# Second layer norm's rows behind the last maxima and the residual sum, and seven unread products in the drain

### What is the reference?

```python
h = neighborhood_attention(layer_norm(x, ln1_g, ln1_b), w_qkv, b_qkv, rpb, w_proj, b_proj, nh, k)
x = x + h
y = layer_norm(x, ln2_g, ln2_b)
y = jax.nn.gelu(y @ w1 + b1, approximate=False) @ w2 + b2
return x + y
```

### What was edited?

VectorE: in turn 8 the first chunk's normalised rows move from before the last maxima (`biased(5)`) to behind it, and all three chunks' rows move behind `residual(1)`. GpSimd: the row that adds the second MLP bias to `x_sb` waits until three chunks are normed, for each of the first three chunks. TensorE: in turn 9 (`ln2` there is the turn of the last `bo`), `keep_clock` issues three products before the first `attend`, one before the second sums, and three before the last projection. `keep_clock` exists before; each of its products has 128 rows of weights and 512 columns, goes to a scores bank, and is not read.

```diff
             for c in range(CHUNKS):
-                pool.wait_ge(s_l2, c + 1)
+                pool.wait_ge(s_l2, max(c + 1, CHUNKS - 1))
...
                 turned(bo, 4)
                 project(0)
                 sums(0)
+                if ln2:
+                    keep_clock(3)
                 attend(bo, 3, p)
                 if ln2:
                     transposes(0, V_LN2G, s_l2t, s_l2e, s_l2)
...
                 scores(3)
                 turned(bs, 1)
+                if ln2:
+                    keep_clock(1)
                 sums(1)
...
                 turned(bs, 3)
+                if ln2:
+                    keep_clock(3)
                 output(1)
                 attend(bs, 2, 1 - p)
...
                 if ln2:
                     inverse_roots(0, CHUNKS - 1, 3)
+                biased(5)
+                residual(1)
+                if ln2:
                     normed(0, x_sb, s_l2)
-                biased(5)
-                if ln2:
                     normed(1, x_sb, s_l2)
                     normed(2, x_sb, s_l2)
-                residual(1)
```

### What does the profiler show before the change?

One profiled execution on the slowest core, in us unless ns is written; L12 is line 12 of the kernel. 1 busy time (PEld: TensorE's weight loads), 2 busy tenths in 40 slices (PEclk: granted clock), 3 DMA queues, 4 the chain that ended last, 5 costly groups with the idle time before them and its releaser, 6 DMA issues.

```text
span 257.9 us, 7929 instructions
## 1 busy us (share of the span) xinstructions
PE 227.0 (88%) x3306; PEld 169.6 (66%) x3306; DVE 137.2 (53%) x652; ACT 96.2 (37%) x184; POOL 87.5 (34%) x84
## 2 busy tenths in 40 slices
PE   1346999999999998799999999999999997169995
PEld 0344433886678753468888897979797976154774
DVE  1391491001110049828586968787778799925001
ACT  2335477000000031436444444444545447066530
POOL 0016599930000000004747454444444444601000
PEclk9999999999999999999999999999999998589999
DMA  6309700000000000011111111101111100000112
GB/s 184 82 7 257 279 3 0 3 3 3 3 5 3 3 0 1 11 31 23 31 22 31 18 34 19 33 16 31 22 29 19 30 12 3 1 3 0 33 30 61
DMA packets 26676, 8.86 MB, mean 34 GB/s; under 512 B 24224, under 2 KB 26224, under 8 KB 26512
## 3 DMA queue, kind: packets, MB, share of 16 engines
q1 hardware_dynamic: 25040, 6.89, 11.6%
q10 hardware_dynamic: 1344, 0.78, 1.2%
q0 software_dynamic: 256, 0.69, 0.8%
HBM read 5.20 MB, written 0.79 MB: 23 GB/s over the span
## 4 chain that ended last, share of the span: by engine, by line
PE 78%; DVE 14%; DMA 3%; ACT 2%; issue 1%; ACTq 1%; DVEq 0%
PE bank L675 10%; PE bank L583 8%; PE bank L591 8%; PE bank L687 8%; PE pair L652 7%; PE bank L705 6%; PE bank L570 4%; PE bank L775 4%; PE bank L785 4%; PE pair L661 4%; DVE xn L899 3%; DMA vaug<-in_ow 3%; PE pair L570 3%; PE pair L599 2%; DVE shown L933 2%; DVE stat L885 2%
## 5 line engine op out<-in xcount | busy, mean ns | idle before, releaser
L364 POOL TENSOR_TENSOR shown<-shown,nm 128x512 f32<-128x512 f32 x48 | 49.9, 1040 | 114.3 <-DVE nm L933 114.3
L933 DVE CUSTOM_DVE_ANT_0 shown<-bank,bias_sb 128x128 f32<-128x128 f32 x192 | 43.9, 283 | 15.3 <-PE bank L675 15.2
L459 ACT ACTIVATE prob<-bank 128x512 f32<-128x512 f32 x48 | 28.6, 597 | 43.9 <-PE bank L687 43.8
L675 PE MATMUL bank<-kc,qm 96*128 96x128 f32 x192 | 32.3, 291 | 0.1
L687 PE MATMUL bank<-cst,shown 128*128 128x128 f32 x192 | 31.0, 285 | 1.4 <-POOL shown L364 1.4
L878 DVE TENSOR_TENSOR uh<-uh,bank 128x512 f32<-128x512 f32 x6 | 4.1, 688 | 48.6 <-PE bank L591 48.6
L675 PEld LDWEIGHTS bank<-kc,qm 96*128 96x128 f32 x192 | 25.3, 190 | 4.0 <-DMA qm<-qc 0.5
L705 PE MATMUL bank<-prob,vaug 128*32 128x32 f32 (+1 forms) x1152 | 21.8, 210 | 5.5 <-DVE x_sb L971 5.3
L652 PE MATMUL pair<-xT,wqk_sb 97*96 97x256 f32 x96 | 24.8, 382 | 0.1
L705 PEld LDWEIGHTS bank<-prob,vaug 128*32 128x32 f32 x1152 | 15.1, 112 | 14.4 <-issue 6.9
L591 PE MATMUL bank<-vw,diag 128*32 128x128 f32 (+3 forms) x912 | 22.3, 257 | 0.0
(11 more groups left out here) (109 smaller groups left out, 326.7 us busy)
## 6 DMA issues: line engine op xcount, KB each, us to landing
qm<-qc SPq DMA_DIRECT2D x96, 24.0 KB
bias_sb<-in_bias SPq DMA_DIRECT2D x1, 1536.0 KB, 10.4
x<-in_x SPq DMA_DIRECT2D x4, 192.0 KB, 5.1
x_sb<-in_x SPq DMA_DIRECT2D x4, 192.0 KB, 7.3
out<-x SPq DMA_DIRECT2D x4, 192.0 KB, 2.1
vaug<-in_lw ACTq DMA_DIRECT2D x1, 384.0 KB, 5.7
wo_sb<-in_wo SPq DMA_DIRECT2D x1, 288.0 KB, 4.7
wqk_sb<-in_wqk POOLq DMA_DIRECT2D x1, 288.0 KB, 5.4
```

The source lines that it names most:

```text
L364: nc.gpsimd.tensor_tensor(shown[u % 3][:, :, :], shown[u % 3][:, :, :], nm[u % 3][:, :].unsqueeze(2).to_broadcast([P, HALF, P]), ALU.subtr ...
L459: act.activation(prob[u % 3][:, :, :, :].rearrange("p h i q -> p (h i q)"), p_t[u % 2][:, :], ACT.Exp).then_inc(p_done, 1)
L675: mm = pe.matmul(p_s[u % 2][:, h * P:(h + 1) * P], qm[1 - p][0:QROWS, g, sh, :, :].rearrange("p i q -> p (i q)"), kc[1 - p][0:QROWS, g, FI ...
L933: last = nc.vector.tensor_tensor_reduce(shown[u % 3][:, h, :], p_s[u % 2][:, h * P:(h + 1) * P], bias_sb[:, g, f * HALF + h, :], 1.0, LEAS ...
```

### How fast was the old version?

| | before |
|---|---|
| device time, median of 3 | 259.43 us |
| profiled execution, its own time | 259.75 us |
| profiled execution, span | 257.9 us |
| granted TensorE clock, mean | 0.98 |
| busy TensorE / VectorE / ScalarE / GpSimd | 227.0 / 137.2 / 96.2 / 87.5 us |

### What happened to the run time?

The kernel now needs 1.4% less time.

| | before | after |
|---|---|---|
| device time, median | 258.87 us (4 runs) | 255.92 us (4 runs, 253.99 to 256.32) |
| ratio to before | | 0.9862, 95% interval 0.9814 to 0.9911 |
| profiled execution, time and span | 259.75 and 257.9 us | 255.81 and 254.0 us |
| busy TensorE | 227.0 us | 230.8 us |

The kernel is 2.95 us faster by the medians (259.43 us was the median of the three runs at hand before). The ratio is taken over all runs of both and stands for 3.6 us of the 258.87 us.

A forecast was written before the change was run, and what follows sets the result against it. The prediction took VectorE to set the drain's end and TensorE at full clock to bound the 24.9 us behind. Its terms, -1.75 - 1.5 + 0.4 + 1.3 = -1.55 us, gave 257.8 us, range 256.0 to 259.4 us.

The forecast's parts named there:

- The residual sum moves ahead of the rows and ends early: Drain, VectorE: with maxima and residual sum first, that sum ends near 219.5 us; 5.3 us of normalising moves under TensorE's work.
- The first three unread products end 5.1 us behind the first transposes: Before the attend products: full clock back near 221.3 us, the three end near 223.1 us, 1.75 us gained.
- From the attend products to the second sums 1.1 us less, with the fourth product: Drain, TensorE: full clock takes 1.5 us off the 5.5 us; the fourth unread product gives 0.4 us back.
- The last three products cost 1.3 us: Before the last projection: three products take 2.7 us, TensorE waits only some 1.4 us there, so 1.3 us lost.
- The 24.9 us behind stay: From the hidden products to the end: 24.9 us unchanged, as bound by TensorE at full clock.
- The other side: Drain: half clock through all seven products, 12.6 us where gaps hide about 6; kernel ends at 260.5 us; no separate chance.

### Why was the prediction wrong?

Forecast was 257.8 us, a gain of 1.55 us in the drain, with a range down to 256.0 us. Measured was 255.92 us, 2.95 us by the medians: the direction was right, the size too small, and the time just outside the range. The forecast was counted from the 259.43 us of three runs, and the fourth brought the median before to 258.87 us, which is 0.56 us of the distance.

The main cause of the gain is the order on VectorE, with the residual sum ahead of the normalised rows and GpSimd's bias row kept out of them, and the unread products keep what it brings. This order without the unread products put the MLP's first products, the hidden products, 3.36 us earlier, but lost 2.57 us again, as the clock fell to half ahead of them and they took 8.07 us in place of 5.50 us: the kernel took 258.21 us, a ratio of 0.9969 (0.9934 to 1.0005), which is not clear of noise. The seven unread products alone gave nothing: 259.76 us, ratio 1.0024. So neither is enough by itself. Together they gave 2.13 us between the same mark ahead of the drain (the last attend products before TensorE's 0.72 us pause) and the end, in both traces of the changed kernel, and in its two series of times ratios of 0.9862 and 0.9821.

Point by point:

- *The residual sum moves ahead of the rows and ends early.* Right. It began 1.5 us behind the first transposes (217.71 against 216.24 us), where it had been 6.5 us (224.47 against 218.00 us), and the rows ran under TensorE's work. The forecast called what moves 5.3 us of normalising: the rows took 5.16 us before the change (1.05 and 4.11 us), and 5.31 us was TensorE's wait.
- *The first three unread products end 5.1 us behind the first transposes, against 6.85 us: 1.75 us gained.* Right: the attend products began 5.07 us behind them. The clock came back about 3.3 us behind the start of the transposes, where 3.25 us was taken from before. This holds for executions in which the clock falls in the pause ahead of the transposes. The forecast took that for granted, while three traces of kernels that differ only behind that place kept full clock there, and the three products took 2.74 us in them and not 3.73 us. Two untraced executions of the changed kernel had a mean clock of 1.000, and so no fall either. That both of its traces had the fall is luck for this step.
- *From the attend products to the second sums 1.1 us less, with the fourth product.* Right in the sum: 4.40 us against 5.47 us. Its two terms, 1.5 us for the clock and 0.4 us for the product, were not measured apart.
- *The last three products cost 1.3 us.* This is the step that failed. From the second sums to the hidden products it took 3.34 us against 2.67 us, so they cost 0.67 us. The forecast added 2.7 us for the three and took off only the 1.4 us wait. They took 2.58 us, and two more pieces of the chain became shorter: TensorE went on 0.22 us after the start of the sums, whose 0.50 us had to end before VectorE could divide, and the last projection took 0.21 us and not 0.48 us.
- *The 24.9 us behind stay.* Right, 24.95 us, but it was left out that this hangs on those three products. With the first three products and the order, and without the last four, the clock fell in the waits around the last sums, the hidden products took 8.17 us, and the kernel 256.47 us.
- *The other side: the clock stays at half through all seven products.* It didn't: it was full before the third of them had ended, and for the last four.

Put together, the stretch from the first transposes to the hidden products fell by 2.18 us (14.99 to 12.81 us), where 1.55 us were forecast; 0.63 us of it is the last three products.

The rest of the distance to the measured time is open. The spans of the two profiled executions differ by 3.9 us, of which 1.8 us lie ahead of everything that was changed. In two traces of the changed kernel the first convolution product began at 41.66 and at 43.17 us, so the start differs by up to 1.5 us between executions of one kernel, and the range was set with too little room for it. A second source is executions in which the clock does not fall in the pause, of which the changed kernel had at least two in eight: with that pause filled by an eighth unread product the part from the mark to the end took another 0.94 us less in the trace. How much of the median this makes is not shown: the medians of that kernel and of the changed one are 254.94 and 255.07 us.

GpSimd's part was not priced apart in the forecast. With the changed kernel's bias row waiting for its own chunk again, VectorE's twelve normalised rows took 5.11 us in place of 3.74 us, and the kernel 256.92 us, ratio 0.9931. From the mark to the hidden products it was 14.42 us, against 13.04 us in the trace with the pause filled, both at full clock. The section "Who interferes with whom" of the Trainium skill's page SBUF — State Buffer says that VectorE's tensor_scalar can enter a mode that takes a port pair shared with GpSimd, and that the later of the two then waits. The traces agree in the effect: twelve tensor_scalar rows beside one GpSimd instruction took 3.74 us, beside three 5.11 us, while the reciprocal, which reads PSUM, took 0.94 to 0.95 us with GpSimd at work and 0.96 us without. The 1.37 us lost are less than the 2.03 us that the two further instructions take, so the rows were not held for all of that time. Whether the mode is the one named, no run here shows.

### What carries over to other kernels?

Where one engine's long block stands ahead of a short instruction that frees a bank, put the short one first. Then look at the clock of what comes behind: work that is moved forward leaves the waits behind it, and here the following products at half clock took back 2.57 of 3.36 us. Unread products paid here in a short wait directly ahead of long TensorE work: the last three cost 0.4 us, and with the fourth ahead of them they saved 2.67 us behind. Ahead of a wait that outlasted three of them by 3.40 us they brought nothing. And before a difference of two spans is given to a change, take a mark in the untouched part: here 1.8 of 3.9 us were not its own. The mean clock of each execution is worth a look too, as it can show what no trace caught.

### What did the runs show of the hardware?

- TensorE's clock did not behave the same in the same pause. Ahead of the first transposes it fell from 2.4 to 1.2 GHz (1.00 to 0.50) in four traces and stayed full in three, with equal instructions up to there, after the same 0.72 us of idle time. The section "Part 1: The HAM clock gate" of the Trainium skill's page TensorE: Matmul & The Clock Gate says that the number of slow products of one kernel varies from run to run. These traces agree as far as they are of kernels with equal instructions up to the pause. Of the changed kernel itself both traces have the fall, while two of its other six executions have a mean clock of 1.000 and so none.
- The clock came back 3.3 us after TensorE resumed work in the kernels before and after (224.85 to 228.1, and 216.24 to 219.6 us), but 6.1 us after it with the seven unread products alone (222.99 to 229.1 us), with TensorE busy for all of it.
- GpSimd's addition slowed VectorE's tensor_scalar rows: by 1.37 us for two more instructions of 1.0 us beside them.
- In four of the eight traces the clock was also at half for about 3 us between 24 and 29 us, and in these the first convolution product began at 41.48 to 41.66 us; in the other four it was full there, and that product began at 42.69 to 43.43 us. Both kinds occur in the changed kernel.
